# A ring of ten places for the kept rows, and the transposes of the new rows moved ahead of the edge products

## The diff under test

The places of `kept` become ten in place of eight, with an index and a use count of their own (`kslot`, `kuses`); ring and waits of all other buffers stay at eight. To make room, the staging rows of the edge features lose their own buffers: they lie in `found_i`, which is used later, and there are three stages in place of four; GpSimd waits once, before it fills `found_i`, until all feature parts are stored. In TensorE's step `transposes2` stands ahead of `edges`.

```diff
+KRING = 10
-STAGES = 4
+STAGES = 3
...
+        self.kslot, self.kuses = (KRING, uses) if serial else (n % KRING, n // KRING)
...
-        kept = sb("kept", [P, S1, PAIR, 2 * D + XW])
+        kept = sb("kept", [P, KRING + 1, PAIR, 2 * D + XW])
...
-        self.e = sb("e_rows", [P, STAGES, ROW])
-        self.part = sb("e_parts", [P, STAGES, PARTS, ROW], BF16)
+        both = v["found_i"][:, :, :].rearrange("p k r -> p (k r)")
+        self.e = both[:, 0:STAGES * ROW].bitcast(F32).rearrange("p (s r) -> p s r", r=ROW)
+        self.part = both[:, STAGES * ROW:STAGES * ROW + STAGES * PARTS * ROW // 2].bitcast(BF16).rearrange("p (s g r) -> p s g r", s=STAGES, r=ROW)
...
+        if k == 0:
+            pool.wait_ge(self.features.s_parts, 16 * PARTS * self.features.n)
...
-                    hold(dve, stored[t.slot], stored_count(t.slot, t.uses))
+                    hold(dve, stored[t.kslot], stored_count(t.kslot, t.kuses))
...
-                    hold(pool, base_added, t.freed_m(RING))
-                    pool.dma_start(kept[:, t.slot, :, D:KEPT], base_tab[t.n]).then_inc(xn_in[t.slot], 16)
+                    hold(pool, base_added, t.freed_m(KRING))
+                    pool.dma_start(kept[:, t.kslot, :, D:KEPT], base_tab[t.n]).then_inc(xn_in[t.kslot], 16)
...
+                if (t := T(7)) and first:
+                    transposes2(t)
                 if t := T(2):
                     edges(t)
-                if (t := T(7)) and first:
-                    transposes2(t)
                 if t := T(1):
                     if first:
                         transposes(t)
```

More of the change, by code:

```diff
@@ L261, in build @@
         xg_sems = [sem(f"xg_in{k}") for k in range(RING)]
-        stored_sems = [sem(f"stored{k}") for k in range(RING)]
+        stored_sems = [sem(f"stored{k}") for k in range(KRING)]
         regs = [nc.sync.alloc_register(f"lane_at{k}") for k in range((SETS + 1) * LANES + LANES - LATE)]
@@ L543, in __init__ @@
         self.rows, self.s_found, self.s_vec, self.links = v["dst_rows"], v["s_found"], v["s_vec"], v["links"]
+        self.features = v["features"]
     def gpsimd(self, pool, n):
         k = n - FOUND_AT
+        if k == 0:
+            pool.wait_ge(self.features.s_parts, 16 * PARTS * self.features.n)
         if 0 <= k < 2 * TC:
@@ L826, in one_layer @@
     win_in = v["win_sems"][layer]
-    xn_in = [sem(f"xn_in{k}_") for k in range(S1)]
+    xn_in = [sem(f"xn_in{k}_") for k in range(S1 if first else KRING + 1)]
     xg_in = [*v["xg_sems"], sem("xg_in_long")]
@@ L835, in stored_count @@
     def stored_count(slot, uses):
-        return uses_before(slot) * 16 * (PAIR + 1) + uses * per_store
+        return (0 if first else len(range(slot, NB, KRING))) * 16 * (PAIR + 1) + uses * per_store
     raw_stats = sem_first("raw_stats")
@@ L928, in after_neighbour @@
         if t.n >= PER:
-            slot, uses = (t.n - PER) % RING, (t.n - PER) // RING
+            slot, uses = (t.n - PER) % KRING, (t.n - PER) // KRING
             eng.wait_ge(stored[slot], stored_count(slot, uses + 1))
@@ L970, in store_rows @@
                     row = stored_node(t, j) + (t.lane + j) * P
-                    sp.dma_start(new_dram[bass.ds(row, P), :], kept[:, t.slot, j, 0:D]).then_inc(stored[t.slot], 16)
+                    sp.dma_start(new_dram[bass.ds(row, P), :], kept[:, t.kslot, j, 0:D]).then_inc(stored[t.kslot], 16)
             def fetch_second(n):
@@ L1028, in load @@
                 if not first:
-                    sp.dma_start(kept[:, RING, 0, D:KEPT], long_base[bass.ds(f, 1)].rearrange("o p c -> (o p) c")).then_inc(xn_in[RING], 16)
+                    sp.dma_start(kept[:, KRING, 0, D:KEPT], long_base[bass.ds(f, 1)].rearrange("o p c -> (o p) c")).then_inc(xn_in[KRING], 16)
                 return row, node
@@ L1047, in finish @@
             def finish(t, record, f):
-                for k in range(RING):
-                    sp.wait_ge(stored[k], stored_count(k, len(range(k, NB, RING))))
+                for k in range(KRING):
+                    sp.wait_ge(stored[k], stored_count(k, len(range(k, NB, KRING))))
                 sp.wait_ge(ev_ready if first else rows_ready, t.m * PAIR + PAIR if first else t.m + 1)
-                sp.dma_start(new_dram[bass.ds(record[0], GRID), :], kept[0:GRID, t.slot, 0, 0:D]).then_inc(stored[RING], 16)
+                sp.dma_start(new_dram[bass.ds(record[0], GRID), :], kept[0:GRID, t.kslot, 0, 0:D]).then_inc(stored[KRING], 16)
                 if first:
-                    sp.dma_start(long_base[bass.ds(f, 1)].rearrange("o p c -> (o p) c"), kept[:, t.slot, 0, D:KEPT]).then_inc(stored[RING], 16)
-                wait_apart(sp, stored[RING], f * 32 + 32 if first else f * 16 + 16, passed)
+                    sp.dma_start(long_base[bass.ds(f, 1)].rearrange("o p c -> (o p) c"), kept[:, t.kslot, 0, D:KEPT]).then_inc(stored[KRING], 16)
+                wait_apart(sp, stored[KRING], f * 32 + 32 if first else f * 16 + 16, passed)
             second_pass(sp, n_long, load, chunk, finish)
@@ L1158, in residual @@
                 if not t.serial:
-                    hold(dve, stored[t.slot], stored_count(t.slot, t.uses))
+                    hold(dve, stored[t.kslot], stored_count(t.kslot, t.kuses))
                 dve.wait_ge(hn_ready, t.n + 1)
                 parts = "p j (c m) -> p j c m"
-                dve.tensor_tensor(kept[:, t.slot, 0:b, 2 * D:].rearrange(parts, c=PARTS_X), xn[0:NT, t.slot, 0:b, :].rearrange(parts, c=PARTS_X),
+                dve.tensor_tensor(kept[:, t.kslot, 0:b, 2 * D:].rearrange(parts, c=PARTS_X), xn[0:NT, t.slot, 0:b, :].rearrange(parts, c=PARTS_X),
                                   hn[0:NT, t.half, :, 0:b, :].rearrange("p c j m -> p j c m"), ALU.add).then_inc(xo_ready, 1)
@@ L1167, in add_base @@
                 b = t.tiles
-                dve.wait_ge(xn_in[t.slot], (t.m - (NB - 1)) * 16 if t.serial else (t.uses + 1) * 16)
+                dve.wait_ge(xn_in[t.kslot], (t.m - (NB - 1)) * 16 if t.serial else (t.kuses + 1) * 16)
                 if not t.serial:
-                    hold(dve, stored[t.slot], stored_count(t.slot, t.uses))
-                dve.tensor_tensor(kept[:, t.slot, 0:b, summed], kept[:, t.slot, 0:b, D:2 * D], kept[:, t.slot, 0:b, new],
+                    hold(dve, stored[t.kslot], stored_count(t.kslot, t.kuses))
+                dve.tensor_tensor(kept[:, t.kslot, 0:b, summed], kept[:, t.kslot, 0:b, D:2 * D], kept[:, t.kslot, 0:b, new],
                                   ALU.add).then_inc(base_added, 1)
@@ L1264, in new_rows @@
                     dve.wait_ge(xo_ready, t.n + 1)
-                    dve.tensor_tensor(kept[:, t.slot, 0:b, new], kept[:, t.slot, 0:b, new], g[:, :, MUL1:2 * SW],
+                    dve.tensor_tensor(kept[:, t.kslot, 0:b, new], kept[:, t.kslot, 0:b, new], g[:, :, MUL1:2 * SW],
                                       ALU.add).then_inc(rows_ready, 1)
@@ L1270, in new_rows @@
                     for j in range(b):
-                        ins = dve.scalar_tensor_tensor(out=kept[:, t.slot, j, summed], in0=rows_ps[t.half][0:NT, j, :],
-                                                       scalar=node_attr(t, j), in1=kept[:, t.slot, j, summed],
+                        ins = dve.scalar_tensor_tensor(out=kept[:, t.kslot, j, summed], in0=rows_ps[t.half][0:NT, j, :],
+                                                       scalar=node_attr(t, j), in1=kept[:, t.kslot, j, summed],
                                                        op0=ALU.mult, op1=ALU.add)
@@ L1279, in stats2 @@
                 for j in range(t.tiles):
-                    ins = dve.bn_stats(st2[:, j, :], kept[:, t.slot, j, new])
+                    ins = dve.bn_stats(st2[:, j, :], kept[:, t.kslot, j, new])
                 ins.then_inc(raw_stats2, 1)
@@ L1478, in node_h2 @@
                 for j in range(t.tiles):
-                    ins = act.activation(h2[:, :, j, :], in_parts(kept[:, t.slot, j, 2 * D:]), ACT.Relu, bias=nmr2[:, t.half, j:j + 1],
+                    ins = act.activation(h2[:, :, j, :], in_parts(kept[:, t.kslot, j, 2 * D:]), ACT.Relu, bias=nmr2[:, t.half, j:j + 1],
                                          scale=rs2[:, t.half, j:j + 1])
@@ L1495, in scale_pre @@
                 for j in reversed(range(t.tiles)):
-                    act.activation(kept[:, t.slot, j, 0:2 * D].rearrange("p (k c) -> p k c", k=2), pre_ps[0:NT, j, :, :], ACT.Copy,
+                    act.activation(kept[:, t.kslot, j, 0:2 * D].rearrange("p (k c) -> p k c", k=2), pre_ps[0:NT, j, :, :], ACT.Copy,
                                    scale=node_attr(t, j)).then_inc(ev_ready, PAIR // t.tiles)
@@ L1508, in store_last @@
                     row = act.snap(last_at[t.lane + j], min_val=0, max_val=N) + (t.lane + j) * P
-                    act.dma_start(new_dram[bass.ds(row, P), :], kept[:, t.slot, j, 0:D]).then_inc(stored[t.slot], 16)
```

(3 more changed lines are left out.)

## The program it belongs to

```python
h = jnp.maximum(_layernorm(x), 0.0)
x = x + _L0_gnn_ref(h, edge_attr_4, edge_attr_8, ...)
h = jnp.maximum(_layernorm(x), 0.0)
x = x + _L1_gnn_ref(h, node_vec1, src, dst, edge_attr_4, edge_attr_10, ...)
# one layer, in outline
w = act(edge_embed @ fc_w1) @ fc_w2              # silu in the first layer, relu in the second
msg = concat(w_ss * xs[src] * sh0, w_vv * dot(xv[src], sh1), w_sv * xs[src] * sh1, w_vs * xv[src] * sh0)
agg = segment_sum(msg, dst, num_segments=n)
out = agg @ W2 + own_features @ W_self           # the first layer also gates its vectors by silu
```

## Baseline

| | before |
|---|---|
| median of three runs | 2264.48 us (2259.97 to 2266.35) |
| profiled execution | 2276.05 us, its span 2274.3 us |
| TensorE matmul busy | 2162.6 us (95%) |
| TensorE weight load busy | 2040.0 us (90%) |
| VectorE busy | 1914.9 us (84%) |
| ScalarE busy | 1922.4 us (85%) |
| GpSimd busy | 1762.0 us (77%) |

### One profiled run, no edit

The page is one execution under the profiler, slowest core; times in us unless marked ns, Lnnn a source line. Parts: engine busy times, 40 slices in busy tenths (PEclk is TensorE's granted clock), DMA queues, the critical chain, the costliest instruction groups (busy, mean ns, idle before and its releaser), DMA issues. The chain is left out here.

```text
span 2274.3 us, 79375 instructions
## 1 busy us (share of the span) xinstructions
PE 2162.6 (95%) x21999; PEld 2040.0 (90%) x22000; DVE 1914.9 (84%) x8658; ACT 1922.4 (85%) x5200; POOL 1762.0 (77%) x2131
## 2 busy tenths in 40 slices
PE   3999999999999999999999999959999999999998
PEld 2888999888899889999999999949999999999997
DVE  5887999888899889999898998827888888888886
ACT  2777989888888779988999999838999999999996
POOL 5876888788888888778777777518888888888884
PEclk9998999999999999999999999959999999999998
DMA  3456666566565555544544454317777777777775
GB/s 82 111 142 158 164 161 164 135 152 146 144 155 135 137 122 134 135 130 131 136 131 133 128 137 129 104 61 189 203 202 202 204 202 202 201 204 203 203 201 144
DMA packets 459511, 350.18 MB, mean 154 GB/s; under 512 B 182125, under 2 KB 432368, under 8 KB 459072
## 3 DMA queue, kind: packets, MB, share of 16 engines
q0 software_dynamic: 57872, 136.60, 25.0%
q1 hardware_dynamic: 342369, 139.67, 24.7%
q10 hardware_dynamic: 58832, 68.83, 8.7%
HBM read 193.04 MB, written 151.77 MB: 152 GB/s over the span
## 5 line engine op out<-in xcount | busy, mean ns | idle before, releaser
L1657 PE MATMUL out_ps<-w_out,aggT 128*128 128x128 f32 (+1 forms) x4932 | 603.5, 272 | 32.2 <-issue 17.7
L1657 PEld LDWEIGHTS out_ps<-w_out,aggT 128*128 128x128 f32 x4932 | 587.4, 193 | 39.3 <-issue 25.8
L1070 POOL DMA_INDIRECT xg<-in_x,win x411 | 485.2, 1181 | 120.3 <-issue 107.7
L1070 POOL DMA_INDIRECT xg<-table,from_row x411 | 438.7, 1067 | 147.4 <-issue 95.9
L1642 PE MATMUL agg_ps<-sel,msg 128*128 128x128 f32 x3708 | 522.5, 282 | 8.2 <-DVE msg L1247 5.5
L1642 PEld LDWEIGHTS agg_ps<-sel,msg 128*128 128x128 f32 x3708 | 460.0, 194 | 16.6 <-DVE msg L1247 8.5
L1451 ACT ACTIVATE msg<-pw,win 128x64 f32<-128x64 f32 x1233 | 345.9, 364 | 3.1 <-DVE pw L1228 3.1
L1462 ACT COPY aggT<-agg_ps 128x768 f32<-128x768 f32 (+1 forms) x310 | 248.8, 803 | 35.9 <-PE agg_ps L1642 17.8
L1083 POOL TENSOR_TENSOR rs<-ve,neghalf 128x4 f32<-128x4 f32 x206 | 249.9, 1213 | 17.1
L1417 ACT ACTIVATE hn<-xn,nmr,rs 128x192 f32<-128x192 f32 x411 | 201.6, 542 | 52.8 <-DVE nmr L1179 51.8
L1496 ACT ACTIVATE kept<-out_ps,a_sb 128x320 f32<-128x320 f32 x410 | 194.3, 525 | 41.7 <-PE out_ps L1686 32.3
(11 more groups left out here) (194 smaller groups left out, 5089.8 us busy)
## 6 DMA issues: line engine op xcount, KB each, us to landing
base_tab<-kept ACTq DMA_DIRECT2D x205, 320.0 KB
kept<-base_tab POOLq DMA_DIRECT2D x205, 320.0 KB
xn<-in_x SPq DMA_DIRECT2D x411, 80.5 KB, 2.0
table<-kept SPq DMA_DIRECT2D x400, 80.0 KB
out<-kept SPq DMA_DIRECT2D x400, 80.0 KB
ee_parts<-e_parts SPq DMA_DIRECT2D x54, 294.0 KB
ee_sb<-ee_parts SPq DMA_DIRECT2D x411, 22.5 KB, 3.5
win<-in_edge_rec SPq DMA_DIRECT2D x412, 3.0 KB, 3.6
```

The source lines that it names most:

```text
L1070: pool.indirect_dma_start(out=xg[:, t.slot, j, 0:D], out_offset=None, in_=edge_rows, in_offset=bass.IndirectOffsetOnAxis(ap=at, axis=0)).t ...
L1657: ins = pe.matmul(rows[0:NT, j, c0:c1], aggT[:, t.half, j, k, :], w[f"out{k}_"][:, :], start=fresh, stop=True, skip_group_check=not fresh)
```

## Measured

The kernel needs nearly the same time, 0.49% more.

The changed kernel takes 2277.03 us in the median against 2265.51 us before, both over 20 executions: ratio 1.0049, 95% interval 1.0034 to 1.0065. The ratio leaves out one slow execution of the changed kernel (2303.21 us, at a granted clock of 0.972 where the others have 0.976 to 0.982). It is slower by 0.5%, where 2239 us was forecast.

A forecast was written before the change was run, and what follows sets the result against it. The prediction took TensorE to bound both layers: 2264 us, less 20 for layer 1's store wait and 5 for the new order, gives 2239 us, between 2221 and 2260 us; chance 0.80 of being faster by over 0.3%.

The forecast's parts named there:

- TensorE bounds both layers, and only its idle time in layer 1 can be won: TensorE busy 1126.07 of 1150 us in layer 1, 680.00 of 680 us in layer 2; some 24 us winnable.
- the residual's wait for stores and TensorE's idle time ahead of the output products are one delay: Layer 1: VectorE's 20.4 us and TensorE's 21.2 us are the same wait, almost wholly removed by ten places; 20 us counted.
- 25 us: Layer 1: the store wait's gain scaled from 167 to 205 turns; 20 us counted, since some may return as another wait.
- the new order removes no work and gives 5 us: Layer 1: three transposes move; ScalarE's copy starts some 0.1 us earlier, shortening 26.6 us before the radial product's weight load.
- the sum: The forecast's total for the whole kernel: 2264 - 20 - 5 = 2239 us.
- the strongest way to slower: Transposes between half-height products: 0.23 us idle weight load twice a turn, 47 us, giving 2291 us; slower at all: chance 0.08.
- three staging places cost nothing: Edge-feature staging: three places instead of four should cost nothing, being reused nine steps apart.

## Afterwards

### Why the prediction was wrong

The main cause: some products use 64 rows of TensorE's array and others 128. The moved transposes use 128 rows and now stand between two groups of 64, the `pre` products and the edge products, so that TensorE goes from 64 rows to 128 and back once more in every turn of layer 1. Those two changes of height cost 0.30 us a turn. This was measured with one and the same added product of 128 rows, on the kernel with the ring of ten and the old order: it made a turn 0.56 us longer between these two groups and 0.26 us longer next to other products of 128 rows. A turn stands here for the median from 900 to 1397 us, where the turns are regular: 6.65 us before the change and 6.79 us after.

The order alone, without the ring, made the kernel 15.7 us slower (ratio 1.0061, 1.0036 to 1.0086); the ring of ten with the old order made it 8.1 us faster (0.9964, 0.9946 to 0.9981). Together that is +7.6 us, and the change measured +11.5 us, within these intervals.

- That TensorE bounds both layers, and only its idle time in layer 1 can be won: right for the regular turns of layer 1 and for layer 2, which did not change. It left out that from 400 to 700 us not only stores but GpSimd too holds up the turns: the profile of the kernel before has a mean turn of 7.07 us there, and with the ring of ten, where no wait for stores is left, it is still 7.12 us.
- That the residual's wait for stores and TensorE's idle time ahead of the output products are one delay, worth 20 us: this step failed. With the ring of ten and the old order, the wait for stores went from 20.4 us between 300 and 1450 us to none, but TensorE's idle time ahead of the output products only from 21.2 to 14.5 us, and the time by 8.1 us. Behind the stores VectorE waited 47.7 in place of 41.7 us for GpSimd from 60 to 1500 us. And the profiled execution of the kernel before was 10.5 us over the median, so its waits were not typical. Of 25 us the prediction had allowed 5 us to come back as another wait.
- That the new order removes no work and gives 5 us: this step failed most. The way of the gain was right and its size was too small: ScalarE's copy now waits for the edge products instead of the transposes, starts 0.59 in place of 0.37 us ahead of the sums in a regular turn, and the idle time ahead of the radial product's weight load went from 26.6 to 0.4 us between 300 and 1450 us, some 0.16 us a turn. But where a product stands is part of its price: the sum put the two changes of height at nothing, and they cost 0.30 us a turn. The net, 0.14 us, made the regular turn 6.79 us.
- That the strongest way to slower is a change of height that costs 0.23 us and comes twice, 47 us: the right mechanism, named but given only as a remote case. The 0.23 us, an idle weight load, belongs to the way out of the edge products' last group and still comes once, now ahead of the next turn's transposes. The way up behind the `pre` products and the way down to the edge products show less idle weight load, 0.07 and 0.17 us a turn. And the loss did not reach the end in every turn: from 400 to 700 us the changed kernel got through 2.9% more products than the kernel with the ring of ten and the old order, and the order alone cost 15.7 us and not 29 us (205 x 0.14).
- That three staging places cost nothing: they were in the kernel with the ring of ten and the old order, which was faster; they were not tried by themselves.

The Trainium skill (TensorEngine Tiling (Array Packing), Tiling Modes, Key Properties) says that a change of the tiling mode, not only of the tile, drains TensorE. The trace agrees: two added products of 64 rows start 0.70 us after the `pre` products, as the edge products do without them (0.69 us), and an added product of 128 rows at the same place starts 0.80 us after them.

### What to carry to other kernels

On an engine that is never idle, moving instructions need not be free: look at what stands on either side, and keep products of one height together. Price a place by adding a product that needs no data, once there and once among its like. A wait that shows in the trace can hide the next one behind it: here 20.4 us of waits for stores went, and 8.1 us were won. Size it on a profiled execution that is near the median.

### What was not expected of the hardware

With more TensorE time some turns were shorter, in one profiled execution each. From 420 to 700 us the kernel with the ring of ten and the old order had a mean turn of 7.12 us, and 6.94 us with two more products of 64 rows on TensorE. In that stretch GpSimd's power operation on the variances (L1089) took 1830 ns on average with the ring and the old order, 1384 ns with the two added products and 1323 ns in the changed kernel, for the same 128x4 values. The means mix lengths that lie far apart: with the ring and the old order 14 of 40 take about 2.80 us and the rest 1.04 to 1.37 us, in the changed kernel 5 of 41 take about 2.80 us. Every one of the 2.80 us runs beside VectorE's products for the messages (`msg<-pw,she`), and none of those of 1.04 us does. A longer operation also meets more of VectorE's work, so this shows no cause. Why it is longer in a tighter schedule was not tried and stays open.
